# A graph layer with mixture of experts: the table of sums becomes the output tensor, and ScalarE's order changes in the scoring stage

**Profile.** How to read it: one execution, slowest core, us unless ns; L and a number is a source line. 1 busy time by engine, 2 the same in 40 slices (tenths; PEclk the granted TensorE clock), 3 DMA queues, 4 the chain that set the end, 5 groups by cost and what they waited for, 6 DMA issues and landing times. The chain is left out here.

```text
span 6189.5 us, 119151 instructions
## 1 busy us (share of the span) xinstructions
PE 5156.4 (83%) x26902; PEld 4165.8 (67%) x26903; DVE 3884.6 (63%) x15383; ACT 2679.5 (43%) x5162; POOL 2662.3 (43%) x2192
## 2 busy tenths in 40 slices
PE   8994888888899999999947787889989544499996
PEld 5553777777778877888836676677777444366664
DVE  4553888778777887787746566666767466333332
ACT  2221444444444544455547676666666211122221
POOL 0001788888778888878700000000000177444443
PEclk9997999999999999999979999999999655699998
DMA  4446999999999999999977766666666433344445
GB/s 130 126 122 192 273 283 282 282 285 287 281 279 287 287 282 280 285 282 286 282 195 168 166 158 151 150 147 153 147 147 142 136 97 95 107 84 79 80 84 130
DMA packets 948770, 1193.28 MB, mean 193 GB/s; under 512 B 314225, under 2 KB 772095, under 8 KB 948317
## 3 DMA queue, kind: packets, MB, share of 16 engines
q1 hardware_dynamic: 488664, 666.37, 39.8%
q0 software_dynamic: 413376, 464.45, 30.1%
q10 hardware_dynamic: 46532, 60.64, 3.3%
HBM read 848.44 MB, written 353.57 MB: 194 GB/s over the span
## 5 line engine op out<-in xcount | busy, mean ns | idle before, releaser
L770 POOL DMA_INDIRECT sc_src_p<-rows_table,sc_src_i x1600 | 1996.3, 1248 | 499.3 <-issue 454.1
L1490 PE MATMUL ag_part<-ag_rows,ag_hot 125*128 125x256 f32 x4752 | 1163.5, 398 | 244.3 <-DVE ag_hot L1379 242.7
L1490 PEld LDWEIGHTS ag_part<-ag_rows,ag_hot 125*128 125x128 f32 x4752 | 908.0, 197 | 433.0 <-DVE ag_hot L1379 315.0
L959 PE MATMUL sc_zt<-sc_src_p,all_ident 125*125 125x256 f32 x3200 | 796.0, 393 | 142.1 <-DMA sc_src_p<-rows_table,sc_src_i 141.8
L815 ACT ACTIVATE sc_z<-sc_zt 125x1024 f32<-125x1024 f32 x400 | 409.7, 1024 | 1141.6 <-PE sc_zt L959 1133.7
L884 PE MATMUL sc_zt<-ed_pt,sc_hot_first 128*125 x3200 | 788.6, 390 | 59.9 <-DVE sc_z L1055 31.5
L1055 DVE SCALAR_TENSOR_TENSOR sc_z<-sc_zt,sc_z 125x1024 f32<-125x1024 f32 x400 | 489.1, 1223 | 505.0 <-ACT sc_z L815 500.5
L959 PEld LDWEIGHTS sc_zt<-sc_src_p,all_ident 125*125 125x125 f32 x3200 | 607.1, 193 | 282.4 <-DMA sc_src_p<-rows_table,sc_src_i 190.6
L1623 POOL IOTA mx_eight_i<- 125x32 int32 x1 | 0.2, 168 | 1769.1 <-POOLq L67 1769.1
L884 PEld LDWEIGHTS sc_zt<-ed_pt,sc_hot_first 128*125 128x125 f32 x3200 | 591.9, 192 | 148.3 <-issue 70.0
L1455 ACT ACTIVATE ag_rows<-ag_rows,ag_att 125x256 f32<-125x256 f32 x1600 | 660.1, 495 | 18.5
(11 more groups left out here) (243 smaller groups left out, 7070.4 us busy)
## 6 DMA issues: line engine op xcount, KB each, us to landing
spill<-sc_src_p SPq DMA_DIRECT2D x400, 448.0 KB
ag_rows<-spill SPq DMA_DIRECT2D x200, 896.0 KB
sc_dst_b<-dst_flat SPq DMA_DIRECT2D x400, 125.0 KB
ag_low_b<-low_flat SPq DMA_DIRECT2D x200, 250.0 KB, 6.5
ex_x<-lists SPq DMA_DIRECT2D x52, 520.0 KB
sc_src_p<-rows_table,sc_src_i POOLq DMA_INDIRECT x1600
rows_table<-pj_proj ACTq DMA_DIRECT2D x25, 896.0 KB
spill<-sc_src_p SPq DMA_DIRECT2D x400, 52.0 KB
```

The lines of the kernel that those rows point to most:

```text
L770: pool.indirect_dma_start(out=src_p[:, b, j].rearrange("p a d -> p (a d)"), out_offset=None, in_=T.rows_table.rearrange("n a d -> n (a d)" ...
L959: mm = pe.matmul(zt[0:R, b % 2, j, :], T.ident[0:R, 0:R], src_p[:, b, j, 0, :], start=False, stop=False, skip_group_check=True)
L1490: mm = pe.matmul(part[k][:, 0:D], hot[k][:, t], rows[:, b, k * J + t], start=t == 0, stop=t == J - 1)
```

**Starting point.**

| what | value |
|---|---|
| median of three runs | 6189.92 us (6187.65 to 6190.9) |
| profiled execution, its own time | 6191.58 us |
| its span | 6189.5 us |
| TensorE busy | 5156.4 us, 83% |
| VectorE busy | 3884.6 us, 63% |
| ScalarE busy | 2679.5 us, 43% |
| GpSimd busy | 2662.3 us, 43% |
| granted TensorE clock, mean | 0.915 |
| DMA traffic | 1193.28 MB, mean 193 GB/s |

**Task.**

```
xn = layernorm(x)
z = leaky_relu((xn @ W_s.T)[src] + (xn @ W_t.T)[dst], 0.2);  e = z @ W_attn
alpha = exp(e - max over src) / sum over src
agg[dst] += xn[src] * alpha
x = x + agg @ W_fc.T + b_fc + linear_attention(xn)          # first residual step
xn = layernorm(x)
top 2 of 8 experts per node, weights w by softmax
x = x + sum over the two experts of w_e * (gelu(xn @ W1[e] + b1[e]) @ W2[e] + b2[e])
return x
```

**Patch.** The table of sums is no longer a tensor of its own: the output tensor gets 512 more rows and takes its place. So the aggregate stage stores into the output tensor, mix reads from it, and the experts stage adds into it. The transfer from the table to the output and the wait for it are removed. The host takes the first 12,500 rows. In the score stage, ScalarE does its part of linear attention before the one-hot matrices of further blocks, where it did it behind them.

```diff
@@ score, block.scalar, body
                 if not isinstance(c, int) or c + 4 < NC:
                     indices(c + 4, b)
+                attend(t, n)
                 if not isinstance(c, int) or c + 2 < NC:
                     hots_of_more(c + 2, (b + 2) % 4, regs)
-                attend(t, n)
@@ experts
-        y_made, sum_out = sem("y_made"), sem("sum_out")
+        y_made = sem("y_made")
...
             sp.wait_ge(y_free, total + 1)
             sp.sem_inc(T.passed, 1)
-            sp.dma_start(T.out.rearrange("n d -> (n d)").rearrange("(q f) -> q f", f=2000),
-                         T.sum_table[0:N, :].rearrange("n d -> (n d)").rearrange("(q f) -> q f", f=2000)).then_inc(sum_out, 16)
-            sp.wait_ge(sum_out, 16)
@@ build
-    T.sum_table = nc.dram_tensor("sum_table", [N + BLK, D], F32).ap()
+    T.sum_table = out
@@ kernel
-    out = nc.dram_tensor("out_x", inputs["x"].shape, F32, kind="ExternalOutput").ap()
+    N = inputs["x"].shape[0]
+    out = nc.dram_tensor("out_x", (N + BLK, D), F32, kind="ExternalOutput").ap()
     build(nc, out, **args)
     r = run_bass_kernel_spmd(nc, [arrays], core_ids=[0])
-    return r.results[0]["out_x"]
+    return r.results[0]["out_x"][:N]
```

**Outcome.** The edit saved 0.57% of the run time.

The changed kernel takes 6153.62 us (median of four, 6148.93 to 6155.36) where the kernel before, on the same chip, takes 6188.78 us (6185.08 to 6190.9). The ratio is 0.9943, 95% interval 0.9925 to 0.996: 35.2 us less. The profiled execution took 6155.36 us with a span of 6153.1 us, 36.4 us shorter than the span before.

The account below looks back on a forecast made before the run. The prediction took the final copy to set the kernel's end, and full DMA engines and a busy TensorE to hold the score stage. It summed 6189.9 - 42 + 0 for the order = 6148 us, range 6132 to 6160 us.

Parts of the forecast that it names:

- The copy is worth 42 us on the path: End of kernel: nothing else runs beside the final copy, all of it on the path; 42 us taken off.
- Without the copy, the closing of the stage follows the last addition directly: End of kernel, behind the last addition: the closing stays and takes 1 to 2 us.
- ScalarE's order counts for nothing: Score stage: reordering ScalarE's pieces counted as 0, within some 8 us either way.
- The reason that I gave: Score stage: DMA engines full, TensorE busy 1378 of 1500 us, ScalarE waits 656 us; reordered pieces have chunks to spare.
- TensorE's wait for the attention features: Score stage: 11 us of waiting that earlier exponentials could feed a little sooner; counted within the 0.
- Stores, reads and additions cost the same in the output tensor: Transfers now going to the output tensor: same bytes, same descriptors, so nothing counted.
- The rival that each block of additions would be dearer: Experts stage: 51 blocks of additions each 1.1 us longer, 56 us, time 6204 us; chance of slower 0.02.
- The sum: Whole kernel: 6189.9 - 42 = 6148 us, with nothing counted for the order or the output tensor.

**Why the prediction was right on the copy and wrong on the closing behind it.**

The main cause first: the gain is the final copy of 12.8 MB from the table to the output, beside which no engine had work left. Two copies in a row were issued 42.0 us apart, so that is what it takes in series; and with the table changed alone, ScalarE's order left as it was, the time fell by the same share (ratio 0.9942) as with the whole change (0.9943).

- **The copy is worth 42 us on the path.** I had it from the 43.6 us behind its issue, less 1 to 2 us, and from the busy share of the DMA engines in the last 48 us, 0.87, which is 41.8 us. Measured in series: 42.0 us. This step held, but that the busy share came to the same number is luck. Its parts in those 48 us (queue, packets, MB, share of the 16 engines), the copy first and the last addition second:

```profile
q1 hardware_dynamic: 272, 12.80, 81.5%
q0 software_dynamic: 288, 0.26, 5.0%
```

The copy's data are 39.1 us of it and the addition's 2.4 us, and the 2.4 us of completion behind the copy's data, in which the DMA engines are idle, are not in it: one error made up for the other. By the Trainium skill, DMA: Bandwidth & Descriptors, section "Anatomy of one DMA — SWDGE (gpsimd) path", a DMA issued from GpSimd takes about 2.0 us plus its bytes at 436 GB/s, and most of the fixed part is the wait until the last byte is confirmed in memory. The 2.4 us between the last data and the next issue are near that fixed part, though SyncE issued this copy. The whole would be an estimate of 31.4 us by that fit, and this copy from memory to memory took 42.0 us: the measurement decides.

- **"Without the copy, the closing of the stage follows the last addition directly", and is 1 to 2 us.** The closing is what passes between the last visible work and the end of the span. This is the step that failed: it took the closing to lie wholly behind the copy, and so to stay as short without it. Behind the copy the closing was indeed 1.6 us (43.6 us from the copy's issue to the end, less 42.0). Without the copy it is not 1.6 but 6.1 us, counted from where SyncE would have issued it: in every kernel with a copy SyncE issues it 3.9 to 4.0 us after the start of the last addition, and the span ends 10.1 us after that start. The 4.5 us more were hidden beside the copy before. A kernel with a copy of 128 KB had the same 10.1 us, a quarter of the copy gave 17.6 us, and two fills of 1.9 us on GpSimd behind its last wait made it 12.0 us. So GpSimd's branch goes on in series for 10.1 - 4.2 = 5.9 us after its last wait. Behind a copy came 1.6 us (2.3 us where the copy was done twice). If those are a part that both branches share, which no run shows, the other 3.6 to 4.3 us are GpSimd's own. Removing the copy changed which of two branches ends last, from SyncE's to GpSimd's; so the tail shrank by 47.5 - 10.1 = 37.4 us and not by 42.

- **ScalarE's order counts for nothing.** Done alone, it gave a ratio of 1.0004 (0.9995 to 1.0013), so between 3 us less and 8 us more: no effect was seen, and a small loss is not excluded. The reason that I gave fits the profile and was not tested by itself: ScalarE waited 656 us of 1500 for TensorE before and 648 after, TensorE's wait for gathered rows is 62 and 61 us of the same stretch, and the DMA engines are at a share of 1.01 in both. TensorE's wait for the attention features, which the earlier exponentials could have shortened, stayed too: 11.4 us before, 11.6 us after.

- **Stores, reads and additions cost the same in the output tensor.** The 204 additions span 755.1 us into the old table and 755.0 us into the output tensor. The last of them started 1.1 us later in the changed kernel, within the scatter of its runs, so no dearer store or read ahead of them was seen either. The rival that each block of additions would be dearer did not occur.

- **The sum.** 42.0 less 4.5 that came out of hiding is 37.5 us for the tail; the last addition happened to start 1.1 us later, which leaves 36.4 us between the spans, and 35.2 us between the medians. I had taken off 42 and 35.2 came back. Of the 6.8 us between, 4.5 are the closing; the rest, the 1.1 us ahead of the tail and the 1.2 us between spans and medians, is no more than the runs scatter. My 6148 us were 5.6 us low against 6153.62, as the kernel before ran 1.1 us faster beside the changed one than the 6189.9 us that I started from.

**What to carry to other kernels.**

Before the last transfer of a kernel is removed, ask which other engine would end the program then, and how late: all the time from the transfer's issue to the end is the most that can come back, and an engine whose own closing ran beside the transfer keeps part of it. The transfer's own price is measured cheaply by doing it twice, and who ends last by adding a known small piece of work to one engine's branch at a time. An order of instructions on an engine that waits for 44% of a stage (656 of 1500 us) is better tried alone: here its effect was too small to be seen beside the copy's, and stayed open.

**What the runs showed that I had not expected.**

- An engine without any busy instruction can still set the end. From the end of GpSimd's last wait to the end of the span pass about 5.9 us, where behind a copy on SyncE only 1.6 to 2.3 us pass; SyncE's branch, released at about the same time, fits a transfer of 128 KB into it. Which part of GpSimd's closing takes the time is not seen in the trace and was not tried.

- The stretch ahead of the tail varied more in the experiments: the kernel before ran from 6180.16 to 6201.64 us in 15 runs beside them, where its four runs beside the changed kernel had kept within 6 us. In the profiles the end of the score stage differs. Its last one-hot was made at 3117.1 to 3122.9 us in the four kernels with the new order and a table of their own, and at 3112.4 us in the kernel before, which has the old order and its own table. With the output tensor as the table it was 3113.0 and 3112.4 us by the new order and 3111.1 us by the old one. So in kernels with a table of their own the new order may cost some us, up to the 8 us that the timed runs of the order alone leave open, and with the output tensor as the table the profiles show no more than 2 us. As no profile of the kernel before was taken beside the others, I can't say whether this is the order, where the tables lie, or chance. It lies ahead of the tail, and the tail carries the gain.
